# Two of sixteen input products of a Mamba scan moved from VectorE to GpSimd, with the expert layers reordered

**Trace summary.** The page is one execution under the profiler, slowest core; times in us unless marked ns, Lnnn a source line. Parts: engine busy times, 40 slices in busy tenths (PEclk is TensorE's granted clock), DMA queues, the critical chain, the costliest instruction groups (busy, mean ns, idle before and its releaser), DMA issues. The chain is left out here.

```text
span 3360.8 us, 35775 instructions
## 1 busy us (share of the span) xinstructions
PE 2329.5 (69%) x8112; PEld 1243.4 (37%) x8112; DVE 2311.3 (69%) x3939; ACT 1660.2 (49%) x2484; POOL 2294.0 (68%) x1493
## 2 busy tenths in 40 slices
PE   2318998057787887877877878878778612279991
PEld 1206776023333332333333333333333212157770
DVE  4522111649999999999999999999999966411114
ACT  2313232356666676676666666766666433223320
POOL 4764656237778778778787787787787747745661
PEclk9999999568899998998999999989999955589995
DMA  8613333724444544444444444444444432033335
GB/s 292 191 41 112 97 101 84 200 84 144 148 157 143 156 154 140 159 148 151 153 153 146 155 147 156 153 143 155 145 155 150 133 98 92 22 81 103 100 95 156
DMA packets 402337, 452.92 MB, mean 135 GB/s; under 512 B 47588, under 2 KB 253088, under 8 KB 399968
## 3 DMA queue, kind: packets, MB, share of 16 engines
q1 hardware_dynamic: 361632, 420.75, 40.8%
q0 software_dynamic: 30720, 24.63, 2.7%
q10 hardware_dynamic: 9856, 6.29, 0.6%
HBM read 375.18 MB, written 88.83 MB: 138 GB/s over the span
## 5 line engine op out<-in xcount | busy, mean ns | idle before, releaser
L1336 POOL TENSOR_TENSOR Hst<-Hst,Cb 128x1024 f32<-128x1024 f32 x512 | 1200.9, 2355 | 397.3 <-DVE Hst L1269 392.8
L1434 PE MATMUL Y_a<-Hst,ident 128*128 128x512 f32 x2048 | 1060.0, 661 | 349.5 <-POOL Hst L1336 349.5
L1269 DVE TENSOR_TENSOR_SCAN Hst<-dA,DBX 128x512 f32<-128x512 f32 x1024 | 1188.3, 1201 | 1.3 <-ACT dA L1204 1.3
L1434 PEld LDWEIGHTS Y_a<-Hst,ident 128*128 128x128 f32 x2048 | 408.3, 208 | 961.7 <-POOL Hst L1336 530.5
L1264 DVE TENSOR_TENSOR DBX<-DTX,Bb 128x512 f32<-128x512 f32 x1024 | 652.7, 684 | 19.0 <-issue 11.7
L1204 ACT ACTIVATE dA<-dt,lt 128x511 f32<-128x511 f32 x1024 | 656.9, 711 | 14.5 <-ACT dblT L1129 13.4
L731 POOL DMA_INDIRECT y_rows<-ye,rows_out x320 | 392.6, 1227 | 305.7 <-DVE ye L712 227.7
L681 ACT ACTIVATE hT<-H,b 128x615 f32<-128x615 f32 x256 | 198.0, 774 | 437.0 <-PE H L656 436.8
L530 POOL DMA_INDIRECT xe_slots<-xn,sidx x256 | 257.4, 1005 | 109.5 <-issue 96.8
L666 PE MATMUL Y<-w,hT 128*128 128x128 f32 (+1 forms) x2560 | 301.5, 277 | 27.8 <-ACT hT L681 27.8
L656 PE MATMUL H<-xeT,w 128*128 128x512 f32 (+1 forms) x1024 | 299.2, 444 | 8.8 <-ACT hT L681 6.8
(11 more groups left out here) (137 smaller groups left out, 2464.1 us busy)
## 6 DMA issues: line engine op xcount, KB each, us to landing
Bb<-bc_rows SPq DMA_DIRECT2D x512, 256.0 KB, 3.7
Cb<-bc_rows SPq DMA_DIRECT2D x512, 256.0 KB, 3.4
w<-in_w SPq DMA_DIRECT2D x128, 256.0 KB, 2.9
xe_slots<-empty SPq DMA_DIRECT2D x10, 1983.4 KB, 24.0
xe<-xe_slots SPq DMA_DIRECT2D x64, 258.0 KB
yk<-y_rows SPq DMA_DIRECT2D x32, 512.0 KB, 6.3
y_rows<-zeros SPq DMA_DIRECT2D x8, 1024.0 KB, 14.5
r_head<-r SPq DMA_DIRECT2D x32, 256.0 KB, 3.7
```

Of the source, the lines that this page charges most:

```text
L1269: v_.tensor_tensor_scan(H[:, n % RH, h, :], dA[:, n % RA, h, :], DBX[:, h, :], 0.0, ALU.mult, ALU.add).then_inc(scanned, 1)
L1336: g_.tensor_tensor(H[:, n % RH], H[:, n % RH], Cb[:, s, :].unsqueeze(1).to_broadcast([P, EH, L]), ALU.mult).then_inc(h_times_c, 1)
L1434: ins = mm(Y[:, h, :], ident[:], H[:, n % RH, h, :], start=False, stop=(n == NST - 1))
```

**Starting point.**

| | us |
|---|---|
| median of 3 runs | 3364.59 (3363.74 to 3364.80) |
| the profiled execution's own time | 3362.53 |
| its span | 3360.8 |
| TensorE (PE) busy | 2329.5 (69%) |
| VectorE (DVE) busy | 2311.3 (69%) |
| GpSimd (POOL) busy | 2294.0 (68%) |
| ScalarE (ACT) busy | 1660.2 (49%) |

**Task.**

```python
x = x + 0.5 * ffn(layernorm(x))
x = x + mamba_stack(layernorm(x))
x = x + 0.5 * ffn(layernorm(x))

def ffn(x):                                   # E=32 experts, top 2, capacity 615 slots each
    w, top_i = top_k(softmax(x @ gate_w + gate_b), 2);  w = w / sum(w)
    xe[expert, position] = x                  # position = running count; over capacity is dropped
    he = gelu(xe @ w1 + b1)                   # 128 -> 512
    ye = he @ w2 + b2                         # 512 -> 128
    return sum over the 2 choices of w * ye[expert, position]

def mamba_stack(x):                           # 2 layers, d_inner 256, 16 states
    for i in range(2):
        xc, z = split(layernorm(x) @ in_w.T)
        xc = silu(causal_conv4(xc) + cb)
        dt, B, C = split(xc @ xp_w.T);  dt = softplus(dt @ dtp_w.T + dtp_b)
        h[t] = exp(dt[t] * A) * h[t-1] + (dt[t] * xc[t]) * B[t]     # for each of 16 states
        y = sum over states of h[t] * C[t] + xc * D
        x = x + (y * silu(z)) @ out_w.T
    return layernorm(x)
```

**Patch.** Mamba stage: for the states 11 and 14, GpSimd makes dtx*B in SBUF (DS, from its own copy Bs of the row of B) at its states 4 and 6, and ScalarE writes exp(dt*A) of these states into DBX in PSUM; VectorE then only scans them, with the operands' places exchanged. The rings of B and dA become 7 deep. Pieces of the next unit's head move: the two convolution products go to the start of the unit, the later products, evictions, softplus, mask and sums one state or two earlier; the gate moves from state 1 to state 2, the statistics from 9 and 10 to 13 and 14.

Expert layers: X is loaded four chunks ahead, and the zero fills of the slots are queued behind these loads; in the first layer the reciprocal square root of a chunk's variance is made on VectorE by Newton steps instead of GpSimd's pow; the chunk loop is written out; the second product of expert e-1 is placed between the pieces of the first product of expert e.

```diff
+    XA = 4
+    def load_x(c):
+        if c >= XA:
+            own_wait(sp, spare_s, x_seen, c - XA + 1)
+        sp.dma_start(X[:, c * CT:(c + 1) * CT, :], x_v[c]).then_inc(x_loaded[c % XA], 16)
...
-                per = -(-len(fills) // (NCH - 1))
-                fill_with = {c: fills[(c - 1) * per:c * per] for c in range(1, NCH)}
+                per = -(-(len(fills) - 5) // (NCH - 3))
+                fill_with = {c: fills[5 + (c - 3) * per:5 + (c - 2) * per] for c in range(3, NCH)}
+                fill_with[2] = fills[:5]
...
+                    def token_scalars(c, j, par):
...
+                        ch.step(v.tensor_scalar(ve, mv[:, par, :, 1], EPS, None, ALU.add))
+                        ch.step(v.tensor_scalar(half_bits[:, par], ve.bitcast(I32), 1, None, ALU.arith_shift_right))
+                        ch.step(v.tensor_scalar(guess[:, par], half_bits[:, par], -1.0, float(0x5f3759df),
+                                                ALU.mult, ALU.add))
+                        for it in range(3):
...
+                            ch.step(v.tensor_tensor(q, src, src, ALU.mult))
+                            ch.step(v.scalar_tensor_tensor(q, q, -0.5, ve, ALU.mult, ALU.mult))
+                            ch.step(v.scalar_tensor_tensor(y, q, 1.5, src, ALU.add, ALU.mult))
+                        ch.step(v.scalar_tensor_tensor(nmr[:, par], mv[:, par, :, 0], -1.0, y, ALU.mult, ALU.mult))
...
-                        if within(c, 2):
+                        if mix is not None and within(c, 2):
                             token_scalars(c + 2, j + 1, par)
...
+                    BETWEEN = {1: (0, 1), 2: (2, 3), 3: (4,)}
                     def step(e, jj, q):
...
                             ins.then_inc(h_ready, 1)
-                        if within(e, 1):
-                            transposes(e + 1, *after(jj, q))
-                        pe.wait_ge(g_ready, 2 + KF * e + KF)
...
-                        for s, (at, n) in enumerate(SLOTS):
-                            for k in range(KF):
-                                ins = nc.tensor.matmul(Y[0:n, s * D:(s + 1) * D], hT[:, par, k, at:at + n],
-                                                       w2[:, par, k, :], start=(k == 0), stop=(k == KF - 1))
+                            if k == 2 and within(e, 1):
+                                transposes(e + 1, *after(jj, q))
+                            if k in BETWEEN and not (isinstance(e, int) and e == 0):
+                                results(e - 1, *((jj, q - 1) if q else (jj - 1, RO - 1)), BETWEEN[k])
...
-    RB, RC, RA, RH = 4, 4, 8, 8
+    RB, RC, RA, RH = 7, 4, 7, 8
+    PRE = NST
+    BY_POOL = (11, 14)
+    PRODUCT_AT = {4: 0, 6: 1}
+    POWERS_AT = {12: 11, 15: 14}
...
-    MAKE_AT = {0: (3,), 1: (4,), 4: (5,), 6: (6, 7)}
-    PROJECT_AT = 3
-    LOST_AT, MASK_AT, SUM_AT = 10, 11, 12
-    EVICT_AT = {4: (0,), 5: (1, 2), 7: (3,), 8: (4,), 10: (5,), 12: (6, 7)}
+    MAKE_AT = {3: (5,), 5: (6, 7)}
+    GATE_AT, PROJECT_AT = 2, 2
+    LOST_AT, MASK_AT, SUM_AT = 9, 10, 11
+    EVICT_AT = {4: (0,), 5: (1, 2), 6: (3,), 7: (4,), 9: (5,), 10: (6, 7)}
...
+                def powers_in_psum(n, u, par, layer):
+                    for h in range(EH):
+                        a = OA + h * NST + n
+                        act.wait_ge(scanned, EH * (PRE + NST * u + n) - EH + h + 1)
+                        nc.scalar.activation(DBX[:, h, :], dt[:, par, h, :], ACT.Exp,
+                                             scale=late[:, layer, a:a + 1]).then_inc(powers_ready, 1)
...
+                        else:
+                            i = BY_POOL.index(n)
+                            done = len(BY_POOL) * u + i
+                            dve.wait_ge(reduced, NST * u + n + 1)
+                            own_wait(dve, spare_d, ds_made, done + 1)
+                            for h in range(EH):
+                                dve.wait_ge(powers_ready, EH * done + h + 1)
+                                v_.tensor_tensor_scan(H[:, n % RH, h, :], DBX[:, h, :], DS[:, i, h, :],
+                                                      0.0, ALU.mult, ALU.add).then_inc(scanned, 1)
...
+                def make_dbx(u, i):
+                    own_wait(pool, spare_p, dtx_made, u + 1)
+                    own_wait(pool, spare_p, scanned, EH * (PRE + NST * u + BY_POOL[i] - NST + 1))
+                    pool.wait_ge(Bs_loaded[i], 16 * u + 16)
+                    g_.tensor_tensor(DS[:, i], dtx[:], Bs[:, i, :].unsqueeze(1).to_broadcast([P, EH, L]),
+                                     ALU.mult).then_inc(ds_made, 1)
...
                     product(v, q, w, 2)
+                    evicted(v, 1)
+                    product(v, q, w, 3)
+                    evicted(v, 2)
+                    product(v, q, w, 4)
```

More of the change, by code:

```diff
@@ L124, in load_w2 @@
             sp.dma_start(w2[:, par], w["w2"][e].rearrange("(k p) d -> p k d", p=P)).then_inc(w2_loaded[par], 16)
-        x_loaded = [sem("x_loaded0"), sem("x_loaded1")]
+        XA = 4
+        x_loaded = [sem(f"x_loaded{i}") for i in range(XA)]
         r_loaded = [sem("r_loaded0"), sem("r_loaded1")]
@@ L208, in emit_moe @@
             neg_mean = sb1("neg_mean", [P, 2, CT])
+            half_bits = sb1("half_bits", [P, 2, CT], I32)
+            guess = sb1("guess", [P, 2, CT], I32)
+            ysq = sb1("ysq", [P, 2, CT])
+            NEWTON_STEPS = 13
             if f == 0:
@@ L234, in emit_moe, with steps @@
                 r_nmr = sb1("r_nmr", [P, 2, CT])
[L236 to L244, removed]
+            def steps(step):
+                for c in range(NCH):
                     step(c, c // 2, c % 2)
@@ L253, in _ @@
                 def _(sp):
[L254 to L259, removed]
-                        if c >= 2:
[L261 to L271, removed]
@@ new lines, in load_x, with load_r @@
+                    def load_x(c):
+                        if c >= XA:
+                            own_wait(sp, spare_s, x_seen, c - XA + 1)
+                        sp.dma_start(X[:, c * CT:(c + 1) * CT, :], x_v[c]).then_inc(x_loaded[c % XA], 16)
+                    def load_r(c):
+                        if c >= 2:
+                            own_wait(sp, spare_s, r_seen, c - 1)
+                        sp.dma_start(R[:, c * CT:(c + 1) * CT, :], r_v[c]).then_inc(r_loaded[c % 2], 16)
+                    if mix is not None:
+                        load_r(0)
@@ new lines, in _ @@
+                    load_x(0)
+                    sp.dma_start(gate_w[:], w["gate_w"]).then_inc(gw_loaded, 16)
+                    sp.dma_start(gate_b[:], w["gate_b"].partition_broadcast(P)).then_inc(gb_loaded, 16)
+                    if mix is not None:
+                        sp.dma_start(nw_b[:], nw.partition_broadcast(P)).then_inc(nwb_loaded, 16)
+                        sp.dma_start(nb_b[:], nb.partition_broadcast(P)).then_inc(nwb_loaded, 16)
+                        load_r(1)
+                    for c in range(1, XA):
+                        load_x(c)
@@ L272, in _ @@
+                    if f == 0:
+                        sp.wait_ge(zeros_ready, 3)
+                    for c in range(2, NCH):
+                        if f == 0:
                             for dst, z, src, filled in fill_with[c]:
                                 sp.dma_start(dst[z], src[:]).then_inc(filled, 16)
+                        if mix is not None:
+                            load_r(c)
+                        if c + 2 >= XA and c + 2 < NCH:
+                            load_x(c + 2)
@@ L381, in statistics @@
                     def statistics(src, st, dst, st_done, done, used, c, j, par):
-                        if not (isinstance(j, int) and j == 0):
+                        if used is not None and not (isinstance(j, int) and j == 0):
                             own_wait(dve, spare_d, used, 4 * c - 4)
@@ L391, in statistics @@
                         ins.then_inc(done, 1)
+                    def token_scalars(c, j, par):
+                        if not (isinstance(j, int) and j == 0):
+                            own_wait(dve, spare_d, xn_ready, c - 1)
+                        own_wait(dve, spare_d, mv_done, c + 1)
+                        ch = Chain(dve, newton, NEWTON_STEPS * c)
+                        ve, y, q = var_eps[:, par], rstd[:, par], ysq[:, par]
+                        ch.step(v.tensor_scalar(ve, mv[:, par, :, 1], EPS, None, ALU.add))
+                        ch.wait()
+                        ch.step(v.tensor_scalar(half_bits[:, par], ve.bitcast(I32), 1, None, ALU.arith_shift_right))
+                        ch.wait()
+                        ch.step(v.tensor_scalar(guess[:, par], half_bits[:, par], -1.0, float(0x5f3759df),
+                                                ALU.mult, ALU.add))
+                        ch.wait()
+                        for it in range(3):
+                            src = guess[:, par].bitcast(F32) if it == 0 else y
```

(108 more changed lines are left out.)

52 lines of the change are left out of this document (31 added, 21 removed).

**Outcome.** Slower: a run takes 0.92% more time than it did.

The changed kernel takes 3396.41 us (median of 4 runs, 3388.59 to 3400.62), the kernel before 3364.70 us: a ratio of 1.0092, 95% interval 1.0073 to 1.0111. It is 31.7 us slower; 26.6 us faster was forecast, with 3372 us as the upper end of the range.

A forecast was written before the change was run, and what follows sets the result against it. The prediction took a cycle of waits through GpSimd, TensorE and ScalarE to pace the 32 Mamba units; 3364.6 + 20 (Mamba) - 25 (experts) - 22 (first routing) = 3338 us, between 3278 and 3372, faster by over 0.2% at 0.73.

The forecast's parts named there:

- VectorE is outside the cycle: Mamba units: VectorE is not in the cycle of waits, so taking about 2.7 us a unit off it shortens nothing.
- The two products on GpSimd: Mamba units: GpSimd's two new products fall into its idle gaps at states 4 to 8.
- a longer wait at the mask: Mamba units: VectorE's gain of about 2.7 us a unit turns into more waiting at the mask.
- One product by C more in GpSimd's stretch: Mamba units: softplus one state earlier puts six products by C instead of five ahead of state 15, plus 2.35 us.
- TensorE's earlier projection of dt: Mamba units: TensorE projects dt after state 5 instead of 6, minus about 1.9 us a unit.
- The expert layers, minus 47 us: Expert layers: they pay back the Mamba stage's plus 20 us, with minus 25 and minus 22 us.
- minus 25 us for the experts: Experts: results of the previous expert fill TensorE's 27.8 us wait for the Gelu, minus 25 us.
- minus 22 us for the first routing: First routing, paced by GpSimd: pow moved to VectorE and an earlier first scatter, minus 22 us in all.
- 14 for GpSimd's pow: First routing: pow, with three short operations about 2.6 us a chunk, moves to VectorE in six chunks, minus 14 us.
- 8 for an earlier first scatter: First routing: the first scatter, at 53.98 us behind fills queued ahead of X, starts some 8 us sooner.
- the slower case: Mamba units: TensorE's 1.9 us don't return and GpSimd's queue grows, 2.35 us a unit or more: 3393 us; slower at 0.15.
- the faster case: Mamba units: the cycle breaks and VectorE paces the units, 2 us a unit come off, near 3275 us.

**Why the prediction was wrong.**

**The main cause.** The Mamba stage lost more than the expert layers gained. With the expert layers' part alone the kernel took 3305.58 us, so the changed Mamba stage costs 90.8 us. Its units take 64.07 us on the mean instead of 61.25 us, because the moved pieces closed a cycle through VectorE: the mask of the softplus, a wait of 1.89 us for ScalarE's powers of state 11, then eight states of VectorE without idle time, the gate by silu(z) (moved from state 1 to state 2), ScalarE's eviction of the next z, which has to wait for the gate, TensorE's convolution products, which the change placed right behind that eviction, and the softplus that leads to the next mask. In 16 of the 32 units of the changed kernel ScalarE waited 1.8 to 1.9 us for the gate and TensorE 1.6 to 1.7 us for ScalarE, and in eight more ScalarE waited 0.2 to 0.6 us for the gate. From the mask to the gate VectorE took 29.1 us, where it took 23.1 or 24.0 us before; from the gate to the next mask only 2.8 us came back (35.1 instead of 37.9 us).

Two runs that each moved one piece show this cycle. With only the gate put back to state 1 the kernel took 3366.94 us, with units of 63.11 us. With only VectorE's statistics (1.0 us) moved out of the stretch from mask to gate the kernel took 3373.27 us, with units of 63.10 us, and the stretch from gate to mask stayed at 35.1 us. With the gate, the softplus and the sums all moved the kernel took 3314.45 us, so that 82.0 of the 90.8 us came back. A fourth run fits in part: with VectorE's two products put back into the stretch the kernel took 3477.21 us, but only 0.8 us a unit, some 24 of the 81 us that this run lost, are theirs.

**The step that failed: that VectorE is outside the cycle.** The forecast had the units paced by one cycle of waits, from GpSimd's first softplus operation through its queue of products, TensorE's folds and ScalarE's exponentials back to that operation. It held that VectorE is not in it, so that neither a saving nor a delay on VectorE would count. It had followed the chain of waits of the kernel before, where VectorE waited at the mask (1.46 us) and, in every second unit, at the gate (about 2.2 us), and took it that the chain after would run through the same engines. But the change moved the gate, the convolution products and VectorE's statistics, and the forecast has no term for any of the three. What it left out is the old guard on z, by which the eviction of z waits for the gate of the unit before. Before, TensorE had a multiplication by D and the fold of state 0 to do ahead of the convolution products, and the eviction of z waited 13.5 us in all 32 units together, 13.2 us of it for TensorE; after, 50.4 us, 32.8 us of it for the gate.

**The two products on GpSimd.** The forecast had them in GpSimd's idle time and without effect, and VectorE's saved time as a longer wait at the mask. Half of this is right. GpSimd's wait ahead of the softplus grew from 0.38 to 5.26 us in spite of the products, and VectorE's at the mask from 1.46 to 6.58 us. But the saving did count, as VectorE sits in the new cycle: without the products even the shortest units are 0.8 us longer. Most of the saving of 2.7 us is given back at once, since the scan of state 11 waits 1.89 us for powers that ScalarE makes only behind the softplus.

The scan of the states 11 and 14, whose operands the change exchanged, has the same cost as the others, 1206 ns against 1202 ns. The Trainium skill, "SBUF — State Buffer", section "SBUF: two separate sides", has VectorE and GpSimd share a port that a VectorE operation with two inputs in SBUF can hold against a GpSimd one. That scan still has one operand in PSUM and only the other in SBUF, and the trace agrees that neither side lost: GpSimd's products by C took 2355 ns before and 2354 ns after.

**One product by C more in GpSimd's stretch.** The forecast priced the earlier softplus at plus 2.35 us for the sixth product by C and minus 1.9 us for TensorE's earlier projection of dt, and so a unit at 61.5 to 61.8 us. That cycle did not bind. It shows when the gate is back: the shortest units then take 62.4 us, 0.6 us or more above the forecast. With the softplus and sums also moved so that the products of states 10 and 11 leave the stretch, the unit falls by 1.67 us to 61.44 us and the kernel to 3314.45 us.

**The expert layers, minus 47 us.** The sum is near: 52 us between the two traces, 59.9 us by the run of that part alone. The terms were off in opposite ways.

The forecast had minus 25 us for the experts, from TensorE's wait for the Gelu. That wait did go (27.8 us before, 2.1 us after), but the scatter of an expert's first rows repeats every 9.3 us instead of 10.1 us, which is 54 us over the experts of both layers; some 11 us are lost again ahead of them and behind them. TensorE's wait explains half of the 54 us. Where the other half comes from, no wait in the profile shows.

The forecast had minus 22 us for the first routing: 14 for GpSimd's pow, and 8 for an earlier first scatter. The routing gained 9 us. In GpSimd's timeline, the last scatter before (the first came at 53.98 us), then the first and the last after, with the two longest waits between them:

```profile
237.05 0.97 POOL L530 DMA_INDIRECT xe_slots<-xn,sidx  x1 [0.30 <-issue]
...
55.09 1.16 POOL L572 DMA_INDIRECT xe_slots<-xn,sidx  x1 [44.94 <-ACT xn L321]
...
120.24 0.97 POOL L572 DMA_INDIRECT xe_slots<-xn,sidx  x1 [3.47 <-ACT xn L321]
...
144.40 0.97 POOL L572 DMA_INDIRECT xe_slots<-xn,sidx  x1 [3.76 <-ACT xn L321]
...
227.88 0.97 POOL L572 DMA_INDIRECT xe_slots<-xn,sidx  x1 [0.30 <-issue]
```

From the first scatter to the last it took 183.1 us before and 172.8 us after. The 128 scatters follow each other by 1.28 us almost throughout, so GpSimd did pace the chunks, as forecast, and taking the pow away gave 10.3 of the 14 us. The first scatter came no sooner, but 1.1 us later; why, no run shows.

**The ways out that were named.** For the slower case the forecast gave 3393 us, from one more product by C a unit. The measured 3396.41 us lies there by another cause, so that this figure fits is luck. For the faster case, units 2 us shorter, it gave 3275 us; its own terms make 3364.6 - 64 - 47 = 3254 us. Both figures lie outside the range of 3278 to 3372 us that was stated.

**Busy shares.** By the Trainium skill, "Perfetto Trace Analysis", section "Identifying the Most-Contended Engine", the engine with the highest occupancy is to be relieved first. Here VectorE was busiest in the Mamba units (1959 of 2210 us) and was relieved, to 1842 us, and the stage got longer. That does not speak against the relief, as the stage is longer still without it (units of 66.71 us); it shows that the busy share alone does not tell what the unit follows, which is the cycle of waits.

**What to carry to other kernels.**

When a change moves pieces between fixed queues, follow every guard on a reused buffer to its new neighbours, above all an eviction that waits for a late reader: it can pull an engine that had slack into the cycle. Test the membership of an engine in a cycle by moving a microsecond of unrelated work out of the suspected stretch into known idle time; here the unit got shorter by that microsecond. And split a change into independent stages before judging it: the expert layers' part alone is 1.75% faster than the kernel before.

**What the runs showed of the hardware that was not expected.**

In the changed kernel with the gate put back to state 1 (3366.94 us), units of 62.4 us stand beside units of 63.9 and of 65.2 us in the same execution. The difference lies in TensorE's granted clock where the head of a unit starts. By windows (the columns are the busy time of PE, PEld, DVE, ACT and POOL with their counts, then the granted TensorE clock, the DMA share and GB/s), the head of a long unit and of a short one:

```profile
1258.00:1266.00 8.00, 6.55 (x12) 3.02 (x13) 7.22 (x9) 4.81 (x8) 5.38 (x4) 0.62 0.52 175
1133.00:1141.00 8.00, 7.13 (x20) 3.18 (x19) 7.65 (x9) 5.22 (x10) 5.83 (x3) 1.00 0.61 197
```

and the same pieces in the timeline, first the short unit's, then the long one's:

```profile
1132.11 1.98 PE L1549 MATMUL Y_a<-Hst,ident 128*128 128x512 f32 x4 [2.04 <-POOL Hst L1451]
1133.93 0.60 PE L1473 MATMUL HB_a<-ident,xn_a 128*128 128x128 f32 x4
1135.40 1.99 PE L1476 MATMUL HB_a<-hT_a,pk 128*128 128x512 f32 x4 [0.87 <-ACT hT_a L1201]
...
1258.58 2.42 PE L1549 MATMUL Y_a<-Hst,ident 128*128 128x512 f32 x4 [2.04 <-POOL Hst L1451]
1260.79 1.06 PE L1473 MATMUL HB_a<-ident,xn_a 128*128 128x128 f32 x4
1262.72 3.78 PE L1476 MATMUL HB_a<-hT_a,pk 128*128 128x512 f32 x4 [0.87 <-ACT hT_a L1201]
```

At a granted clock of 1.00 (2.4 GHz) the four matmuls of z take 1.99 us; in the long unit they take 3.78 us, nearly twice as long, which is the 1.2 GHz level for that part of a stretch with a mean of 0.62. In the 8 to 9 us ahead of either, TensorE was busy about three quarters of the time at a clock of 0.81 to 0.82, and both heads follow a wait of 2.04 us for GpSimd, so these rows do not tell why one unit came out at the lower level. What it costs is seen, as the lengths of all units sort by these pieces. In the 14 units of 62.1 to 62.5 us the four transposes of xn (L1473) take 0.60 us. In the 11 of 63.8 to 64.3 us they take 1.06 us, and z still 1.99 us. In the five of 65.1 to 65.3 us z takes 3.67 or 3.78 us too. That is up to 2.8 us a unit, and it is why the gate put back gained 0.96 us a unit on the mean and not 1.67.

Two things stay open. In the run without the products on GpSimd (3477.21 us), VectorE's idle time of 2.2 to 4.3 us ahead of the first product of ten units has no releaser in the profile and was not tried by itself; in the kernel before, ten units have 1.1 to 1.3 us of it, in the changed kernel none. And why the granted clock fell for the convolution matmuls of 13 units of that run was not tried either. Together the two make 58 of its 82 us (31 and 33 us, less 6 us that the changed kernel has too); the other 24 us are VectorE's four added halves of a product, less the wait for the powers.
